# A decoder layer's cross-attention on one core: score products of 25 rows on a quarter of TensorE's rows each, value products once per key tile

**Trace summary.** How to read it: one execution, slowest core, us unless ns; L and a number is a source line. 1 busy time by engine, 2 the same in 40 slices (tenths; PEclk the granted TensorE clock), 3 DMA queues, 4 the chain that set the end, 5 groups by cost and what they waited for, 6 DMA issues and landing times.

```text
span 1016.3 us, 21720 instructions
## 1 busy us (share of the span) xinstructions
PE 911.3 (90%) x7093; PEld 414.3 (41%) x7093; DVE 693.2 (68%) x1427; ACT 629.0 (62%) x1072; POOL 642.8 (63%) x751
## 2 busy tenths in 40 slices
PE   6757779999999999999999999999987888998892
PEld 3644333433433433433433433433334344444451
DVE  4577787787777777777777777776546655556644
ACT  3122128678778778778778778776775556666661
POOL 5777856585586586586586587543235466666664
PEclk9657889999999999999999999999999999999997
DMA  5000430203202202202202204101010111111001
GB/s 133 1 1 1 114 81 2 74 2 74 74 2 73 73 0 73 73 6 67 73 13 60 73 20 115 44 14 31 2 51 1 65 64 64 59 37 64 32 1 33
DMA packets 27063, 46.67 MB, mean 46 GB/s; under 512 B 5394, under 2 KB 15354, under 8 KB 27010
## 3 DMA queue, kind: packets, MB, share of 16 engines
q1 hardware_dynamic: 27010, 46.02, 16.7%
HBM read 26.16 MB, written 0.87 MB: 27 GB/s over the span
## 4 chain that ended last, share of the span: by engine, by line
PE 60%; POOL 12%; issue 11%; DVE 7%; ACT 4%; POOLq 2%; DMA 2%; DVEq 1%; SPq 1%; ACTq 0%
PE PS L1461 16%; PE PS L1428 14%; PE PS L1446 14%; POOL hlo L720 7%; PE PS L1297 4%; PE PS L1299 3%; PE PS L1298 3%; DVE mxs L1183 2%; PE PS L1310 2%; POOL wlo L712 1%; POOL tsm L540 1%; PE PS L1363 1%; DVE xe L1217 1%; DMA cb<-comb 1%; ACT exact L771 1%
## 5 line engine op out<-in xcount | busy, mean ns | idle before, releaser
L1183 DVE TENSOR_REDUCE mxs<-PS 128x1 f32<-128x481 f32 (+3 forms) x624 | 397.5, 654 | 127.2 <-PE PS L1428 98.8
L840 ACT ACTIVATE pr<-PS 128x800 f32<-128x800 f32 (+1 forms) x384 | 320.8, 837 | 144.9 <-PE PS L1446 141.6
L1428 PE MATMUL PS<-khi,qbd 128*128 128x481 f16 (+3 forms) x624 | 234.4, 378 | 10.4 <-DVE mxs L1183 10.1
L1461 PE MATMUL PS<-pr,vs 128*18 128x200 f32 x3072 | 205.9, 340 | 3.7 <-ACT pr L840 3.4
L1446 PE MATMUL PS<-qs,ks 109*128 109x400 f16 (+1 forms) x768 | 195.9, 336 | 0.0
L720 POOL TENSOR_TENSOR hlo<-hh,hhi 128x400 f16<-128x400 f32 x128 | 126.9, 1002 | 95.3 <-ACT hhi L902 95.2
L608 POOL TENSOR_TENSOR xlo<-exact,xhi 128x512 f16<-128x512 f32 (+1 forms) x48 | 52.9, 1103 | 138.5 <-ACT exact L763 138.5
L1231 DVE TENSOR_TENSOR hh<-sg,PS 128x400 f32<-128x400 f32 x128 | 72.4, 567 | 95.0 <-ACT sg L909 87.9
L1428 PEld LDWEIGHTS PS<-khi,qbd 128*128 128x128 f16 (+1 forms) x624 | 60.8, 98 | 123.1 <-issue 62.3
L1461 PEld LDWEIGHTS PS<-pr,vs 128*18 128x18 f32 x3072 | 51.8, 96 | 123.9 <-issue 102.3
L909 ACT ACTIVATE sg<-PS 128x400 f32<-128x400 f32 x128 | 63.8, 498 | 47.1 <-PE PS L1299 47.0
(11 more groups left out here) (215 smaller groups left out, 1573.1 us busy)
## 6 DMA issues: line engine op xcount, KB each, us to landing
ks<-khi SPq DMA_DIRECT2D x128, 90.2 KB, 3.1
ct<-in_ctx SPq DMA_DIRECT2D x16, 704.0 KB
ks<-klo SPq DMA_DIRECT2D x64, 90.2 KB, 2.2
cb<-comb SPq DMA_DIRECT2D x6, 800.0 KB, 4.1
wst<-in_L_ffn_Wg SPq DMA_DIRECT2D x8, 256.0 KB, 2.9
wst<-in_L_ffn_Wu SPq DMA_DIRECT2D x8, 256.0 KB, 3.0
wst<-in_L_ffn_Wd SPq DMA_DIRECT2D x8, 256.0 KB, 3.8
cb<-comb SPq DMA_DIRECT2D x2, 600.0 KB, 5.3
```

What stands on the lines that cost most here:

```text
L840: nc.scalar.activation(pr[h][0:w, :, :, :].rearrange("p g h q -> p g (h q)"), score[h][0:w], ACT.Exp, scale=SCALE).then_inc(exp_done, 1)
L1183: nc.vector.reduce_max(mxs[s][0:w, rt, c:c + 1], mxp[unit_slot(s, unit)][0:w, 0:CHW[c]], AXL.X)\
L1428: nc.tensor.matmul(mxp[unit_slot(s, unit)][0:w, 0:CHW[c]], rows, khi[s][:, CHO[c]:CHO[c] + CHW[c]], start=True, stop=True).then_inc(mx_fil ...
L1461: last = nc.tensor.matmul(pvp[32 * c:32 * c + 2 * VW, 2 * N * h:2 * N * (h + 1)], vs[s][:, place:place + 2, :].rearrange("p g i -> p (g i) ...
```

**Timings so far.**

- time, median of 3 runs: 1023.39 us (1021.0 to 1028.32)
- span of the profiled execution: 1016.3 us
- PE busy: 911.3 us (90%)
- DVE, ACT, POOL busy: 693.2, 629.0, 642.8 us
- inside the loop, of the 50 us from 480 to 530 us: PE 49.90, DVE 38.57, ACT 35.87, POOL 37.00 us busy
- granted TensorE clock in that stretch: 1.00
- chain that ended last, by engine: PE 60%, POOL 12%, issue 11%, DVE 7%, ACT 4%

**Computes.**

```python
def _L0_xattn_ref(q, k, v, ...):
    b, lq, d = q.shape                      # 16, 100, 128
    lv = v.shape[1]                         # 1444
    qn = _layernorm(q, qln_g, qln_b)
    q_ = qn @ Wq.T
    kk = _layernorm(k, kvln_g, kvln_b) @ Wk.T
    vv = _layernorm(v, kvln_g, kvln_b) @ Wv.T
    qh = q_.reshape(b, lq, NHEAD, DHEAD)    # 16 heads of 8
    kh = kk.reshape(b, lv, NHEAD, DHEAD)
    vh = vv.reshape(b, lv, NHEAD, DHEAD)
    scores = jnp.einsum('bqhd,bkhd->bhqk', qh, kh) / np.sqrt(DHEAD)
    attn = jax.nn.softmax(scores, axis=-1)
    y = jnp.einsum('bhqk,bkhd->bqhd', attn, vh).reshape(b, lq, d)
    g = jax.nn.sigmoid(qn @ Wg.T + bg)
    return y * g @ Wo.T
```

**Modification.**

- Scores: one product per head, with 25 rows (one row of ones for the maximum, 3 times 8 channels) and 100 columns, placed in one of four 32-row tiles of the array, j = head mod 4. A step has 8 of them: four in one row tile, then the step's first max unit, then four in the next row tile.
- Max units: each uses the 32 rows of four heads and 4 times 32 queries as its 128 weight columns, in one of the row tiles; the four queries left over of each head go into a thirteenth tile of the full depth. The number of units stays 39.
- Values: both halves of a key tile in one go, every second step, one key tile later; `pr` has four buffers in place of two.
- The maximum: VectorE transposes it in 32x32 blocks and GpSimd subtracts it into row 0 of `qs`; the TensorE fill M0, the masking of `qs` and its 13 rows are gone.
- `ks` and `qrows` are laid out with the help of a DRAM tensor: two stores, then 12 loads. VectorE sets `qrows`, `qrest`, `mx` and `ks` at the start.

```diff
@@ -41,14 +41,14 @@
-         15: "G0", 16: "M0", 18: "O0", 19: "V0", 22: "V1", 23: "V2"}
+         15: "G0", 18: "O0", 19: "V0", 22: "V1", 23: "V2"}
 
...
@@ -139,14 +139,16 @@
     HG = H // GR
     GW = HG * N
     QW = H * N
-    RT = -(-QW // P)
-    LASTR = QW - (RT - 1) * P
+    QT32 = N // 32
+    REST = N - 32 * QT32
+    RT = HG * QT32 + 1
     CH = 3
     CHW = [S // CH + (1 if c < S % CH else 0) for c in range(CH)]
     CHO = [sum(CHW[:c]) for c in range(CH)]
     UNITS = RT * CH
-    MROW = 96
-    DEPTH = MROW + RT
+    PARTS = 1 + 3 * DH
+    UNIT = [(tile, c) for cc in range(QT32) for c in range(CH) for tile in (QT32 * r + cc for r in (2, 0, 3, 1))]
+    UNIT += [(RT - 1, c) for c in range(CH)]
     TF = -(-KT // 4)
     KC = 4
     KCW = S // KC
...
@@ -246,6 +248,17 @@
 
         return ap.unsqueeze(1).to_broadcast([n, k, ap.shape[1]])
 
+    q_dram = nc.dram_tensor("q_dram", (2, P, TOK), F16, kind="Internal").ap()
+    k_dram = nc.dram_tensor("k_dram", (2, 2, P, S), F16, kind="Internal").ap()
+
+    def heads(part, j):
+
+        return part.rearrange("(r j d) s -> j d r s", r=HG, d=DH)[j]
+
+    def sheets(planes, k, j):
+
+        return planes[32 * j + 1 + DH * k:32 * j + 1 + DH * k + DH, :, :]
+
     with ExitStack() as ctx:
         def sb(name, shape, dt=F32, stack=ctx):
...
@@ buffers @@
-
-
-        ks = [sb(f"ks{i}", [DEPTH, GR, S], F16, early) for i in range(2)]
+        qbd = [sb(f"qbd{i}", [P, QT32, HG, 32], F16, early) for i in range(2)]
+
+
+        ks = [sb(f"ks{i}", [P, HG, S], F16, early) for i in range(2)]
         vs = [sb(f"vs{i}", [P, KT * H, VW], stack=early) for i in range(2)]
-        qs = [sb(f"qs{i}", [DEPTH, RT * P], F16, early) for i in range(2)]
-        pr = [sb(f"pr{i}", [P, 2, HG, N], stack=early) for i in range(2)]
+        qs = [sb(f"qs{i}", [P, HG, N], F16, early) for i in range(2)]
+        pr = [sb(f"pr{i}", [P, 2, HG, N], stack=early) for i in range(4)]
         mxs = [sb(f"mxs{i}", [P, RT, CH], stack=early) for i in range(2)]
-        mx = sb("mx", [P, RT], stack=early)
...
@@ -487,10 +507,12 @@
                         wait_past(sp, scored, STEPS * (n - 1))
 
                     sp.wait_ge(klo_done, KC * (n + 1))
-                    for k, part in enumerate((khi, khi, klo)):
-                        for g in range(GR):
-                            sp.dma_start(ks[s][32 * k:32 * k + 32, g, :], part[s][32 * g:32 * g + 32, :])\
-                              .then_inc(ks_in[s], 16)
+                    for i, part in enumerate((khi[s], klo[s])):
+                        sp.dma_start(k_dram[s, i], part[:, :]).then_inc(k_stored, 16)
+                    sp.wait_ge(k_stored, 32 * (n + 1))
+                    for k, i in enumerate((0, 0, 1)):
+                        for j in range(GR):
+                            sp.dma_start(sheets(ks[s], k, j), heads(k_dram[s, i], j)).then_inc(ks_in[s], 16)
 
...
@@ -595,9 +616,28 @@
 
                 n, s = num(batch), batch[1]
                 wait_past(pool, mx_filled, UNITS * (n - 1))
-                src = qhi[:, n * N:n * N + N] if isinstance(n, int) else qhi[:, bass.ds(n * N, N)]
-                nc.gpsimd.tensor_tensor(qbd[s][:, :, :], repeat(src, P, H), widen(headmask[:, :], P, N), ALU.mult)\
-                  .then_inc(qbd_done, 1)
+                full, shape = QT32 * 32, [P, QT32, HG, 32]
+                src = qhi[:, n * N:n * N + full] if isinstance(n, int) else qhi[:, bass.ds(n * N, full)]
+                src = src.rearrange("p (t i) -> p t i", i=32).unsqueeze(2).to_broadcast(shape)
+                mask = placemask[:, :].unsqueeze(1).unsqueeze(3).to_broadcast(shape)
+                nc.gpsimd.tensor_tensor(qbd[s][:, :, :, :], src, mask, ALU.mult).then_inc(qbd_done, 1)
+
+            def place_max(batch):
+
+                n, s = num(batch), batch[1]
+                if isinstance(n, int) and n == 0:
+                    pool.wait_ge(qrows_in, 16 * 3 * GR)
+                wait_past(pool, scored, STEPS * (n - 1))
+                pool.wait_ge(max_done, n + 1)
+                full = QT32 * 32
+                src = qrows[:, :, n * N:n * N + N] if isinstance(n, int) else qrows[:, :, bass.ds(n * N, N)]
+                rows = mrow[:, :, :].rearrange("p t i -> p (t i)")
+                nc.gpsimd.tensor_tensor(qs[s][:, :, full:N], src[:, :, full:N],
+                                        rows[:, HG * full:HG * full + HG * REST].rearrange("p (g i) -> p g i", g=HG),
+                                        ALU.subtract)
+                nc.gpsimd.tensor_tensor(qs[s][:, :, 0:full], src[:, :, 0:full],
+                                        rows[:, 0:HG * full].rearrange("p (g i) -> p g i", g=HG),
+                                        ALU.subtract).then_inc(qs_done, 1)
 
             def low_context(batch):
...
@@ GpSimd, phase @@
-                n, s = num(later(batch, 1)), later(batch, 1)[1]
                 if "A" in has and not prepared("T0", num(later(batch, 2))):
                     low_context(later(batch, 2))
                 if "D" in has:
                     gate_values(later(batch, -1))
-                if "B" in has:
-                    if isinstance(n, int) and n == 0:
-                        pool.wait_ge(qrows_in, 16 * 3 * GR)
-                    wait_past(pool, scored, STEPS * (n - 1))
-                    for g in range(GR):
-                        src = qrows[:, g, n * N:n * N + N] if isinstance(n, int) else qrows[:, g, bass.ds(n * N, N)]
-                        last = nc.gpsimd.tensor_tensor(
-                            qs[s][0:96, g * GW:g * GW + GW].rearrange("p (h q) -> p h q", h=HG),
-                            repeat(src, 96, HG), widen(stackmask[:, :], 96, N), ALU.mult)
-                    last.then_inc(qs_done, 1)
                 if "A" in has:
                     if not isinstance(batch[0], int) or num(batch) != -2:
...
@@ -691,13 +714,7 @@
                 if not isinstance(batch[0], int) or 2 <= num(batch) + 3 < B:
                     norm_context(later(batch, 3))
                 if "B" in has:
-
-                    pool.drain()
-                    pool.wait_ge(w_read, w_at("M0", n) + 1)
-                    nc.gpsimd.tensor_tensor(qs[s][MROW:DEPTH, :].rearrange("p (c q) -> p c q", q=P),
-                                            repeat(mrow[MROW:DEPTH, :], RT, RT), widen(rowmask[MROW:DEPTH, :], RT, P),
-                                            ALU.mult).then_inc(max_stacked, 1)
-                    pool.drain()
+                    place_max(later(batch, 1))
                 if isinstance(batch[0], int) and num(batch) == B - 2:
                     token_moments(1 + 2 * TB, slice(0, EARLY * BPB))
                 if isinstance(batch[0], int) and num(batch) == B - 1:
...
@@ -836,8 +853,8 @@
                     if "C" in has:
                         n, h, w = num(batch), u % 2, P if u // 2 < KT - 1 else LAST
                         act.wait_ge(scored, STEPS * n + u + 1)
-                        wait_past(act, pv_done, STEPS * n + u - 1)
-                        nc.scalar.activation(pr[h][0:w, :, :, :].rearrange("p g h q -> p g (h q)"), score[h][0:w],
+                        wait_past(act, pv_done, KT * n + u // 2 - 1)
+                        nc.scalar.activation(pr[u % 4][0:w, :, :, :].rearrange("p g h q -> p g (h q)"), score[h][0:w],
                                              ACT.Exp, scale=SCALE).then_inc(exp_done, 1)
                     name = FILLS.get(u)
...
@@ -975,6 +992,13 @@
                     if k == KT - 1:
                         ins.then_inc(ctx_stats, 1)
 
+            nc.vector.memset(qrows[:, :, :], 0.0)
+            nc.vector.memset(qrest[:, :, :, :], 0.0)
+            nc.vector.memset(mx[:, :, :], 0.0)
+            for s in range(2):
+                last = nc.vector.memset(ks[s][:, :, :], 1.0)
+            last.then_inc(planes_set, 1)
+
             dve.wait_ge(attn_weights_in, ATTN_WEIGHTS)
             context_stats((0, 0), range(KT))
...
@@ VectorE, after the queries @@
+            for j in range(HG):
+                for g in range(HG):
+                    last = nc.vector.tensor_tensor(qrest[:, :, j, REST * g:REST * g + REST], rest,
+                                                   headmask[:, HG * g + j:HG * g + j + 1].unsqueeze(2).to_broadcast([P, B, REST]),
+                                                   ALU.mult)
+            last.then_inc(qrest_done, 1)
 
             def read_work(name, batch):
 
...
@@ -1177,14 +1206,17 @@
                         read_work(name, later(batch, AHEAD[STAGE_OF[name[0]]]))
                     for ahead, unit in mx_units(u, has, UNITS):
                         n, s = num(later(batch, ahead)), later(batch, ahead)[1]
-                        rt, c = unit // CH, unit % CH
-                        w = P if rt < RT - 1 else LASTR
+                        tile, c = UNIT[unit]
                         dve.wait_ge(mx_filled, UNITS * n + unit + 1)
```

(132 more changed lines are left out.)

26 lines of the change are left out of this document (9 added, 17 removed).

**Outcome.** The kernel now needs 12.7% more time.

The changed kernel takes 1151.18 us (median of 5 runs, 1150.47 to 1185.1) against 1021.2 us (median of 5, 1020.8 to 1028.32): slower by 12.7%, ratio 1.1273, 95% interval 1.1226 to 1.1321. The forecast was 988 us, faster by 3.5%.

A forecast was written before the change was run, and what follows sets the result against it. TensorE's issue order was taken to pace the loop, at 37.8 us a batch. From 1023 us, 40 gained in the loop and 5 paid in the prologue gave 988 us, range 955 to 1030.

The forecast's parts named there:

- 40 us gained in the loop: Loop: about 35.3 us a batch, 2.5 less than before, makes 40 us over 16 batches.
- 5 us paid in the prologue: Prologue: VectorE memsets and the detour of the queries through DRAM cost about 5 us.
- eight products for two as 0.06 us each: Score step: small products with their own weights start 0.06 us apart, so four in one row tile cost about 0.22 us.
- TensorE alone would need 33 us a batch, I give half of the gain back: Loop: TensorE needs 33 us a batch, but VectorE's 30 to 31 and two max banks leave about 35.3, 2.5 less.
- the 0.44 us of the forecast: Score step: eight score products and a max unit, row tiles side by side, take 0.44 us for 0.64.
- The wait in the middle of a score step: Score step: a max unit between the two score groups delays the second group when its bank is not free.
- The strongest way to the other side: Score steps: row tiles do not overlap, 0.1 us lost per step, about 1066 us; chance of slower by over 1%: 0.16.

**Why the prediction was wrong.**

The forecast was 988 us, from 40 us gained in the loop and 5 us paid in the prologue. It took 1151 us.

**The main cause, and the step that failed: TensorE lost its clock.** The sum has no term for it: every product was priced at full clock, as the kernel before ran its loop (granted 1.00 over 590.5 us). The change makes TensorE finish sooner and then wait, and puts its work on a quarter of the rows. The granted clock in the loop fell to 0.76 in the profiled execution, and the mean over the whole span from about 0.95 to 0.81 or 0.82 in the others. What that costs is read best with TensorE's phases written out instead of looped, which takes the stops of the next cause away. Then the loop took 642.0 us at a mean clock of 0.87, while a batch of it at full clock took 37.3 us. The last two batches are shorter, since there are no maxima of later batches left to make (31.2 and 30.5 us here). Fourteen batches of 37.3 us and these two come to 584 us: about 58 us of clock. Between the profiled executions this form is 76 us slower than the kernel before (74 us by the medians): 58 us of clock in the loop, 21 us in the prologue and 4 us in the experts, less 7 us that the loop would have won at full clock.

Both the waits and the rows bear on the clock. Waits: with VectorE's reductions cut from 0.65 to 0.41 us and the same products, the clock rose from 0.88 to 0.96 (250 to 700 us) and the time fell by some 70 us to 1027 us. Rows: with a useless product of 400 columns added to each step of the changed kernel, the mean clock over the span was 0.839 to 0.880 when the product used 128 rows and 0.773 to 0.795 when it used 32, beside 0.788 to 0.819 without it.

The Trainium skill, "TensorE: Matmul & The Clock Gate", in its section on the HAM clock gate, says that activity releases the throttle, with two levels only; the trace agrees, as the clock's stretches here are at 0.5 or 1.0 throughout.

**The second cause: the loop's code.** The prediction looked at eight products for two as 0.06 us each and never at their number as instructions. In the kernel before, two batches take 1,396 product and load records of TensorE (700 and 696), in the changed one 1,960 (980 each):

```profile
300.00:375.60 75.60, 75.39 (x700) 30.41 (x696) 58.20 (x125) 56.55 (x87) 52.14 (x53) 1.00 0.19 49
```

```profile
448.40:544.60 96.20, 81.69 (x980) 42.76 (x980) 57.00 (x124) 56.77 (x86) 37.78 (x46) 0.77 0.26 55
```

Between 330 and 680 us the kernel before fetched no packet on instruction queue q8, the changed one 37, and at each of five jumps back TensorE stood for 4.65 to 6.61 us, 27.4 us in all. Writing the phases out removed them and gave 55 us, from 1151.2 to 1095.9 us: 27 us of stops, and 28 us more that I put down to the clock, which lay at 0.5 after each of the five. The Trainium skill, "Runtime: NRT & Kernel Launch", in "Instruction fetch mechanics", gives TensorE room for 2,048 instructions and says that a taken branch forces a fetch when its target lies outside the current window of two pages. Both traces agree with the room: with register and semaphore instructions a turn has about 1,570 records before and 2,130 after. A window of two pages of 256 instructions, as that section has them, does not fit the kernel before, whose turns are three times as long and were not fetched again.

**The step "TensorE alone would need 33 us a batch, I give half of the gain back".** The price of the products was about right where unit and products stand in different row tiles: eight score products and a max unit took 0.48 us at full clock, for the 0.44 us of the forecast and the 0.64 us before. In 5 of the 24 steps the unit stands in the same row tile as the products behind it, and they start 0.21 us after it: about 1 us a batch that the forecast counted as won. But that time was not there to be won. At full clock a batch took 37.3 us, so of the 37.8 us before only 0.5 us went, not 2.5. TensorE waited for an emptied max bank 65.5 and 122.5 us (products and weight loads of the max units) over the whole of the run with the phases written out, against 10.1 and 42.9 us in the kernel before. Nor did VectorE fill its time: it was busy 28.24 of the 37.3 us. With two banks and units that come in pairs, each waits for the other; so I read it, and the shorter reductions, which took 2.2 us off a batch, to 35.1, speak for it. More banks were not tried, nor what pairing the value products gave by itself.

**The wait in the middle of a score step**, which the forecast named as a cost, was not one that shows in the time: moving the max unit behind the score products gave 1109.4 us, not less than 1095.9 us. At nearly the same clock it did shorten a batch by 1.0 to 1.5 us, but the loop's clock was 0.84 instead of 0.87.

**The prologue, forecast at 5 us, took 22.3 us more** to the first exponential (156.7 to 179.0 us). VectorE's five clearing operations last 13.6 us together and push its first statistics from 13.79 to 19.78 us; the first max reduction comes 10.8 us later, at 121.69 for 110.87 us. The other 11.5 us fall between the first max reduction and the first exponential: 45.8 us before, at a mean clock of 0.85, and 57.3 us after, at 0.56. This part is the clock too: with full-depth max units, and the first reduction at 122.0 us, the same stretch took 47.1 us at 0.86. The first part was read from the traces and not tried by itself.

**The strongest way to the other side** was given as row tiles that do not overlap, 1066 us. They did overlap, but for the 5 steps named above, and the kernel was slower even than 1066 us for other reasons. The rivals that were missing are that a TensorE with less to do need not stay at its clock, and that the longer code of a loop can stop it at each turn.

**What to carry to other kernels.**

Before shortening the products of a kernel that has the full TensorE clock, ask whether anything else lets it go faster: time that turns into waits is paid twice, once as wait and once as clock for all the products that follow, those the change did not touch included. Splitting products to use row tiles multiplies instructions; count those of one turn of the loop, and look at the instruction queue of the profile for fetches that go on after the first turn. See that two products meant to overlap stand in different row tiles in every step, not in most. Take the pace of single stretches at full clock beside the mean: it tells what the change is worth by itself (here 37.3 for 37.8 us a batch) and what the clock costs on top.

**What the runs showed that was not expected.**

- Two unused products of the same 400 columns, in the same place: granted clock 0.89 with 128 rows, 0.79 with 32, and 1181.6 against 1214.3 us. Only the deep one raised the clock over that of the kernel without it.
- With the 36 row-tiled max units of a batch at full depth instead, on the same columns, a batch at full clock went from 37.3 to 43.3 us. From a unit to the score products behind it took 0.004 us in another row tile, 0.21 us in the same one and 0.31 us behind a full-depth unit. The Trainium skill, "TensorEngine Tiling (Array Packing)", under "Key Properties", says that changing the tiling mode drains TensorE; the rows agree with a cost of that kind, about 0.10 us beside the same row tile.
- An order of products that shortened a batch by 1.0 to 1.5 us at nearly the same clock did not shorten the loop: 641.8 us at a mean clock of 0.84, 642.0 us at 0.87.
- After a jump back to code that was no longer held TensorE stood up to 6.6 us, and then ran at half clock.
